# Linear attention's causal mask: from VectorE's eviction to mask matmuls and a rectified ScalarE eviction, with the FFN quantization in another place of VectorE's order

**Profile.** One profiled execution on the slowest core, in us unless ns is written; L12 is line 12 of the kernel. 1 busy time (PEld: TensorE's weight loads), 2 busy tenths in 40 slices (PEclk: granted clock), 3 DMA queues, 4 the chain that ended last, 5 costly groups with the idle time before them and its releaser, 6 DMA issues.

```text
span 305.0 us, 6570 instructions; the slowest of 8 cores (301.7 to 305.0 us)
## 1 busy us (share of the span) xinstructions
PE 237.1 (78%) x2498; PEld 149.1 (49%) x2498; DVE 211.8 (69%) x632; ACT 177.1 (58%) x347; POOL 122.2 (40%) x140
## 2 busy tenths in 40 slices
PE   0299645888987699979959484689869899688895
PEld 0144543665775467734844231233434456444674
DVE  2479389999998965652679999986895204764521
ACT  2559984256432478279455532463777984249940
POOL 7010923689664687457943900000000000336420
PEclk9999955597899599997989956555999999799999
DMA  5970486264000000000246463000000000000022
GB/s 135 279 231 3 115 232 208 86 192 142 3 2 0 6 0 2 6 1 1 104 134 176 143 193 82 2 2 1 4 3 4 1 2 2 0 0 2 0 71 69
DMA packets 14966, 20.16 MB, mean 66 GB/s; under 512 B 2072, under 2 KB 12632, under 8 KB 14936
## 3 DMA queue, kind: packets, MB, share of 16 engines
q1 hardware_dynamic: 13848, 18.70, 21.2%
q10 hardware_dynamic: 1088, 1.05, 1.0%
HBM read 13.32 MB, written 6.29 MB: 64 GB/s over the span
## 4 chain that ended last, share of the span: by engine, by line
PE 40%; DVE 37%; ACT 8%; issue 6%; POOL 5%; DMA 3%; SPq 1%; DVEq 0%; POOLq 0%; ACTq 0%
DVE bank L1107 12%; PE bank L1233 8%; PE bank L1326 7%; PE bank L1198 6%; PE bank L1220 5%; PE bank L1185 4%; DVE place L1065 3%; DMA kst<-wall 3%; PE bank L1176 2%; DVE stats L917 2%; ACT place L822 2%; DVE place L1009 2%; DVE mxs L1107 2%; POOL rstd L559 2%; DVE xlo L935 2%
## 5 line engine op out<-in xcount | busy, mean ns | idle before, releaser
L1107 DVE CUSTOM_DVE_ANT_0 bank<-bank,mask_qk 128x128 f32<-128x128 f32 (+3 forms) x128 | 58.3, 522 | 5.3 <-PE bank L1299 5.3
L822 ACT ACTIVATE place<-bank 128x512 f32<-128x512 f32 (+1 forms) x96 | 42.8, 549 | 14.2 <-PE bank L1316 14.0
L557 POOL TENSOR_TENSOR ve<-mv,epsc 128x4 f32<-128x4 f32 x8 | 1.9, 238 | 109.2 <-DVE mv L921 109.2
L622 POOL TENSOR_TENSOR place<-place 128x512 f16<-128x512 f32 x32 | 37.1, 1189 | 13.1 <-ACT place L772 12.0
L581 POOL TENSOR_TENSOR place<-place 128x512 f16<-128x512 f32 x22 | 25.3, 1156 | 14.9 <-ACT place L718 14.9
L772 ACT ACTIVATE place<-place 128x512 f16<-128x512 f32 x32 | 19.4, 629 | 19.6 <-DVE place L1065 19.6
L1233 PE MATMUL bank<-w2q,place 128*128 128x256 f16 x256 | 29.1, 273 | 0.9 <-DVE place L956 0.9
L1299 PE MATMUL bank<-kst,qst 48*128 48x384 f16 (+3 forms) x128 | 21.4, 375 | 10.5 <-DVE mxs L1107 9.0
L1233 PEld LDWEIGHTS bank<-w2q,place 128*128 128x128 f16 x256 | 24.9, 98 | 5.1 <-DVE place L956 1.2
L1176 PE MATMUL bank<-ident,place 128*128 128x128 f32 x64 | 11.9, 343 | 19.2 <-DVE place L929 17.5
L716 ACT ACTIVATE place<-bank,b1c 128x512 f32<-128x512 f32 x32 | 22.4, 700 | 7.2 <-PE bank L1220 5.3
(11 more groups left out here) (155 smaller groups left out, 533.3 us busy)
## 6 DMA issues: line engine op xcount, KB each, us to landing
by_row<-place SPq DMA_DIRECT2D x16, 128.0 KB, 5.0
qst<-by_row SPq DMA_DIRECT2D x4, 512.0 KB, 4.3
kst<-by_row SPq DMA_DIRECT2D x8, 256.0 KB, 5.0
by_dim<-place SPq DMA_DIRECT2D x8, 256.0 KB, 2.3
qst<-by_dim SPq DMA_DIRECT2D x8, 192.0 KB, 3.8
kst<-by_dim SPq DMA_DIRECT2D x8, 192.0 KB, 3.9
x<-x SPq DMA_DIRECT2D x4, 256.0 KB, 5.2
f_stage<-w1t SPq DMA_DIRECT2D x1, 1024.0 KB, 10.7
```

Of the source, the lines that this page charges most:

```text
L622: G.tensor_tensor(Q.alp[:, n % 2, k, :], am[:, k, :], Q.ahp[:, n % 2, k, :], ALU.subtract).then_inc(s["al"], 1)
L822: A.activation(Q.pf[2 * (n % PAIR_SLOTS) + r][:, S2_COL[k]:S2_COL[k] + S2_W[k]], bank_of(L2, ("S2", n, k, r))[:, 0:S2_W[k]], ACT.Exp, scal ...
L1107: V.tensor_tensor_reduce(scores, scores, mask_qk[:, S - keys:S], 1.0, MASKED, ALU.add, ALU.max, Q.mxs[:, head * NT + i:head * NT + i + 1]) ...
```

**Starting point.**

- median of three runs: 307.94 us (307.0 to 308.61)
- profiled execution: 307.12 us
- span of its slowest core in the trace: 305.0 us
- spans of the eight cores: 301.7 to 305.0 us
- TensorE busy: 237.1 us (78%)
- VectorE busy: 211.8 us (69%)
- ScalarE busy: 177.1 us (58%)
- GpSimd busy: 122.2 us (40%)
- chain that ended last: TensorE 40%, VectorE 37%, ScalarE 8%

**Reference program.**

```python
x = x + attn_a(layernorm(x))   # linear attention, 16 heads of 16 dims, causal, with 4 compressive memories
x = x + ffn(layernorm(x))      # 256 -> 1024 -> 256, relu, ternary weights
x = x + attn_b(layernorm(x))   # causal softmax attention with rotary positions
x = x + ffn(layernorm(x))      # the same FFN weights

def attn_a(h):
    sq, sk = elu(h @ w_q.T) + 1, elu(h @ w_k.T) + 1      # positive
    out_m  = (sq . memories) / (sq . memory_norms)       # four memories
    weights = softmax(mean over s of (sq . memory_norms))
    mem_out = sum over memories of out_m * weights
    local  = causal sum of (sq . sk) v / causal sum of (sq . sk)
    return (g * mem_out + (1 - g) * local) @ w_o.T

def quantize(W):                                         # of W1 and W2
    return clip(round(W / (mean(abs(W)) + 1e-5)), -1, 1)
```

**Patch.** Ahead of the products TensorE writes the mask into the two product banks, with four matmuls a step that add -1e30 above the diagonal. The products are then accumulated on top. ScalarE reads the banks with a rectifier and a scale and writes `am`, so the masked places become zero and the others, which are positive, are only scaled. VectorE no longer takes part between the products and `am`.

The quantization moves from sequence 0's chain on VectorE to the weights' chain, cut into pieces `QT`, `Q0`, `Q1` and `VB` that the order string places one by one. The matmul of the means (`GM`) moves behind the outputs of step 2 in sequence 0, and takes its bank there. The FFN's first product waits for the first weight alone and its second product for the rest. The order strings of all five engines are new.

```diff
 ORDER = {
...
 }
...
+GAMMA_AT = 2
 def jobs1(first):
...
-    jobs += [(("GM",), "quant", 1)] if first else []
...
+        if n == GAMMA_AT and first:
+            jobs += [(("GM",), "quant", 1)]
...
@@ ScalarE, chain(Q), linear attention, turn N{n} @@
+                        for k in range(2):
+                            act.wait_ge(s["a"], due(L1, "a", 2 * n + k + 1))
+                            if n >= 1:
+                                act.wait_ge(s["al"], due(L1, "al", 2 * (n - 1) + k + 1))
+                            A.activation(am[:, k, :], bank_of(L1, ("PR", n, k))[:, :], ACT.Relu,
+                                         scale=AS / QS).then_inc(s["am"], 1)
...
@@ VectorE, weights() @@
+                yield "QT"
+                dve.wait_ge(quant_sum, 1)
+                V.tensor_scalar(small[:, 2:4], bank_of(Q0.L1, ("GM",))[:, 0:2], 1.0 / (H * FF), Q_EPS,
+                                ALU.mult, ALU.add).then_inc(quant, 1)
...
+                for n, w in enumerate((w1q, w2q)):
+                    yield f"Q{n}"
+                    dve.wait_ge(quant, 3 + 2 * n)
+                    V.tensor_scalar(f_tmp, f_stage[n], small[:, 6 + n:7 + n], None, ALU.is_lt).then_inc(quant, 1)
+                    dve.wait_ge(quant, 4 + 2 * n)
+                    V.scalar_tensor_tensor(w[:, :, :].rearrange("p a b -> p (a b)"), f_stage[n], small[:, 4 + n:5 + n],
+                                           f_tmp, ALU.is_gt, ALU.subtract).then_inc(quant, 1)
+                yield "VB"
...
@@ VectorE, chain(Q) @@
-                if Q is Q0:
-                    yield "QZ"
-                    quantize()
...
-                        for k in range(2):
-                            dve.wait_ge(s["a"], due(L1, "a", 2 * n + k + 1))
-                            if n >= 1:
-                                dve.wait_ge(s["al"], due(L1, "al", 2 * (n - 1) + k + 1))
-                            V.scalar_tensor_tensor(am[:, k, :].rearrange("p (c s) -> p c s", c=NT),
-                                                   bank_of(L1, ("PR", n, k))[:, :].rearrange("p (c s) -> p c s", c=NT), AS / QS,
-                                                   tri[:, :].rearrange("p (c s) -> p c s", c=1).broadcast_to([P, NT, P]),
-                                                   ALU.mult, ALU.mult).then_inc(s["am"], 1)
...
@@ TensorE, ffn(L) @@
-                            pe.wait_ge(quant, QUANT)
+                            pe.wait_ge(quant, QUANT - 2)
...
+                                    if m == 0:
+                                        pe.wait_ge(quant, QUANT)
...
                     into = take_both(L1, [("PR", n, r) for r in range(2)])
+                    if n == 0:
+                        pe.wait_ge(mask_const, 3)
+                    for first, cols in ((PARTS, slice(PARTS, P)), (0, slice(0, P))):
+                        for r, rows in enumerate(half_rows):
+                            width = cols.stop - cols.start
+                            T.matmul(into[r][:, :].rearrange("p (g q) -> p g q", g=NT)[:, :, 0:width],
+                                     eyes[rows, first:first + P],
+                                     mask_half[rows, cols].rearrange("p (g q) -> p g q", g=1)
+                                     .broadcast_to([PARTS, NT, width]), start=(first == PARTS), stop=False,
+                                     skip_group_check=True)
...
                             ins = T.matmul(into[r][:, g * P:(g + 1) * P], kst[rows, pair, cols], qst[rows, pair, cols],
-                                           start=True, stop=True)
+                                           start=False, stop=True, skip_group_check=True)
...
@@ TensorE, chain(Q) @@
+                    if n - 1 == GAMMA_AT and Q is Q0:
+                        yield "GM"
+                        into = take(L1, ("GM",))
+                        pe.wait_ge(f_sum, 2)
+                        pe.wait_ge(pool_const, ONES)
+                        T.matmul(into[:, 0:2], onesf[:, :], small[:, 0:2], start=True, stop=True).then_inc(quant_sum, 1)
```

More of the change, by code:

```diff
@@ L74 @@
     "pe": (
[L75 to L78, removed]
+        "101111000100110111001101100011010111011001101100110101001100111001010100101111000101100000100111"
+        "111010101110100000100110100001110101101010101101110101010010110111000110101100110011001101101001"
+        "100101100100110100111010001100110011001010100110010010011000100100010010011111011000010100011000"
+        "0"
     ),
     "dve": (
-        "11ww10w01w10ww0100001000000101ww0010110010001001010001000110100110100110001011011111111111010110"
-        "000010010011100100010011011010001001110111011100111010101110101001010110010110110110100100001011"
-        "0101110100011011011"
+        "0w110w1ww11011www0w00011101110000011101101010110w1010w11001110101101010w00001001011111011w011001"
+        "100111011000101011011100010001011000101010101001101010101011000100100001011111101010000010101100"
+        "00101111000010010010101"
     ),
     "act": (
-        "ww1www110101w000010000w11w101100000w101010101001w00100101001100011101010101010011000111110101110"
-        "100000101000111111011110001001010101101010100110110101010100101011101010100110001101100111000010"
-        "100100011111011011"
+        "ww101w0ww1111w0www00110101111w000010101101000110110110011010101010101001010111101111000010100001"
+        "011111100111000000010001111011101010101101010100101001110101101011010110010010001100000011001111"
+        "001111000000001010"
     ),
     "pool": (
-        "w1000101101000000101110100101101001010000001111011111100010111w100010011001111"
+        "w0111101000111101000101011010100101111111110001000000011101000011110100w110000"
     ),
     "sync": (
-        "1wwwww0wwww0w01w101001011010101"
+        "01wwwwwwwwww101w011010101001010"
     ),
@@ L910, in weights @@
                         assert step[0] == MEMS, step
+                yield "QT"
+                dve.wait_ge(quant_sum, 1)
+                V.tensor_scalar(small[:, 2:4], bank_of(Q0.L1, ("GM",))[:, 0:2], 1.0 / (H * FF), Q_EPS,
+                                ALU.mult, ALU.add).then_inc(quant, 1)
+                dve.wait_ge(quant, 1)
+                V.tensor_scalar(small[:, 4:6], small[:, 2:4], 0.5, None, ALU.mult).then_inc(quant, 1)
+                V.tensor_scalar(small[:, 6:8], small[:, 2:4], -0.5, None, ALU.mult).then_inc(quant, 1)
+                for n, w in enumerate((w1q, w2q)):
[6 more added lines that the diff above has]
+                yield "VB"
+                dve.wait_ge(quant, QUANT)
+                for V_of in seqs:
+                    of_heads = V_of.vb[:, :, 0:NH * VB].rearrange("p c (h w) -> p c h w", w=VB)
+                    V.memset(of_heads[:, :, :, D], 1.0).then_inc(dve_const, 1)
+                    V.memset(V_of.vb[:, :, NH * VB:NH * VB + 32 - VB], 1.0).then_inc(dve_const, 1)
             def chain(Q):
@@ L968, in heads_low @@
                                     ALU.subtract).then_inc(s["ol"], 1)
[L970 to L990, removed]
                 def combine(n):
@@ L1057, in chain @@
                 for n in range(10):
-                    if n < 8:
-                        yield f"N{n}"
-                        for k in range(2):
-                            dve.wait_ge(s["a"], due(L1, "a", 2 * n + k + 1))
-                            if n >= 1:
-                                dve.wait_ge(s["al"], due(L1, "al", 2 * (n - 1) + k + 1))
-                            V.scalar_tensor_tensor(am[:, k, :].rearrange("p (c s) -> p c s", c=NT),
-                                                   bank_of(L1, ("PR", n, k))[:, :].rearrange("p (c s) -> p c s", c=NT), AS / QS,
-                                                   tri[:, :].rearrange("p (c s) -> p c s", c=1).broadcast_to([P, NT, P]),
-                                                   ALU.mult, ALU.mult).then_inc(s["am"], 1)
                     if 1 <= n < 9:
@@ L1343, in chain @@
                     rows(L1, ("V", j), Q.xh, Q.xlo, AV, "v")
[L1344 to L1349, removed]
                 for c in range(NT - 1):
```

**Outcome.** Run time went down by 2.5%.

The changed kernel takes 299.9 us (median of four runs, 299.11 to 300.24) against 307.63 us of the kernel before beside it: a ratio of 0.9747, 95% interval 0.9719 to 0.9774, so 2.5% or 7.8 us faster. In some executions some of the cores run at a lower TensorE clock: the ratios leave out most of these executions, averages over six or four cores leave out such cores, and where a median and a ratio differ, the ratio is used.

The account below looks back on a forecast made before the run. The prediction took VectorE to bound the kernel where the change acts, about 40 to 118 us. Winning 5 us from the quantization and some 4 us from the shorter stretch gave 307.9 - 9 = 299.0 us, range 292 to 307.

Parts of the forecast that it names:

- the second attention and the last FFN, expected to win nothing: After the linear attention: the FFN and second attention were expected to start 9 us earlier and keep their length.
- VectorE bounds the linear attention before: Linear attention, about 40 to 118 us: VectorE was taken as the limit, busy 43.21 of 45 us between 50 and 95.
- The quantization ahead of the first chunks is worth 5 us: Start of the linear attention: moving VectorE's 7.4 us quantization behind the first chunks wins 5 us; keys and values must still arrive.
- The shorter stretch is worth only 4 us, since TensorE and ScalarE take over as the limit: Stretch 50 to 95 us: VectorE falls to about 33 us, TensorE rises to about 43, ScalarE to about 41; some 4 us won.
- The mask matmuls were put at 8 us: Linear attention: TensorE gains 64 mask matmuls of 256 columns, about 8 us of work.
- The prediction had GpSimd near 35 us of its stretch: Stretch 50 to 95 us: GpSimd stays near 35 of 45 us with its subtractions of 1189 ns.
- The two terms add to 9 us, and the rest keeps its length: Whole kernel: 5 us from the quantization and some 4 us from the shorter stretch; FFN and second attention keep their length.
- The way to the other side, 311 us, with ScalarE late and TensorE waiting for banks,: Linear attention: ScalarE, late with eviction and copy, makes TensorE wait; the 5 us are eaten, ending at 311; slower given 0.16.

**Why the time came out as predicted, and which steps did not hold.**

The prediction was 299.0 us, range 292 to 307, and 299.9 us was measured, 7.8 us faster than the kernel before. That the total was met so closely was luck. The 9 us forecast were 5 us from the place of the FFN's quantization and 4 us from a shorter linear attention; the rest of the kernel was expected to keep its length. The first term came out at 4.0 us, the second at 0.4 us, and the second attention and the last FFN, expected to win nothing, won 3.8 us; the first FFN between them took 0.3 us longer.

So the gain has two causes of about the same size. In the first half the linear attention begins 4.0 us earlier (first product at 44.8 instead of 48.8 us), because VectorE's quantization no longer stands ahead of it; and it does not get longer with the quantization inside it, because VectorE no longer evicts the masked products. In the second half the new order of the instructions takes 149.3 us where the old one took 153.1 us. The runs, averaged over the cores, in us, where the linear attention is counted from the first product of the sequence that runs ahead (the leading one) to the way out of the other (the trailing one), and the last column from the trailing sequence's way out of the first FFN to the end:

```
                                             first    linear     from first
                                             product  attention  FFN to end
kernel before                                48.8     70.7       153.1
changed kernel                               44.8     70.3       149.3
  mask back on VectorE (6 cores)             45.2     80.0       149.9
  quantization back ahead                    49.8     70.4       150.0
  without the mask matmuls                   44.7     69.9       149.1
  GpSimd's subtractions cut (4 cores)        45.2     65.3       152.2
  ScalarE's copies cut                       45.1     69.6       149.6
changed work in the old order                50.2     80.9       152.9
old work in the new order (6 cores)          49.3     78.9       150.2
```

- **VectorE bounds the linear attention before.** Right, as far as the runs show it. It was busy 43.21 of 45 us there; after the change 32.53. With the mask alone put back on VectorE in the changed kernel it was busy 41.84 us, the linear attention took 80.0 us instead of 70.3, and the kernel took 8.6 us longer (ratio 1.0027 against 0.9747).
- **The quantization ahead of the first chunks is worth 5 us.** Right within the noise. The first products began 4.0 us earlier than before; with the quantization alone put back ahead of them they began 5.0 us later again, and the kernel took 4.6 us longer (ratio 0.9896).
- **The shorter stretch is worth only 4 us, since TensorE and ScalarE take over as the limit.** This step failed. The linear attention kept its length, 70.3 against 70.7 us, and the new limit is neither of the two. The 4 us did not follow from the prediction's own figures either: it put TensorE at about 43 of 45 us, as full as VectorE had been with 43.21. Measured were 40.82 us for TensorE, and 32.93 us for ScalarE, which it put at about 41. The mask matmuls were put at 8 us, as 64 of 256 columns, while half of them have 512. Yet without them the time stayed the same (ratio 0.9775, interval 0.9693 to 0.9857), although TensorE's busy time between 30 and 118 us was 3.4 us shorter (68.1 us on the average of the cores, 71.5 us with them). With ScalarE's copies cut to 32 columns nothing was won. With GpSimd's subtractions cut to 32 columns the linear attention took 65.3 us and the kernel 296.2 us. The subtractions need 1.25 us each, four for a step of both sequences, and GpSimd was at work 23.61 of 25 us in the middle of the linear attention. The prediction had GpSimd near 35 us of its stretch, which was right (36.30), and passed over it because it did not grow. Here the engine that stayed as it was became the limit when the one ahead of it was relieved. TensorE's granted clock rose too in this stretch (0.79 to 0.89); no run changes the clock alone, but with TensorE's work not the limit it is an unlikely cause.
- **The two terms add to 9 us, and the rest keeps its length.** This failed. Undone one at a time in the changed kernel, the two parts add to 13.2 us, and the whole change brought 7.8. The difference is the order, which the prediction gave no term of its own. The old work's linear attention took 70.7 us in its own order and 78.9 us in the changed kernel's; the changed work's took 70.3 us in its own and 80.9 us in the old one. As whole kernels both mixtures were slower than the kernel before: 316 us (ratio 1.0258) for the old work in the new order, 320 us (ratio 1.039) for the changed work in the old order. Work and order can't be priced apart here, as each order was fitted to its work, so the 8.6 and 4.6 us hold for the changed kernel's order alone. The orders of these runs were only adapted, not searched again.
- **The second half.** Its 3.8 us are mostly the order's. From the first FFN's output to the end it took 152.9 us with the changed work in the old order and 150.2 us with the old work in the new order, against 153.1 us before; so 2.9 us follow the order and not the work, and the last 0.9 us are open. Put into the kernel before by itself, that part of the order took 150.2 us as well and gave a ratio of 0.9931 (0.9895 to 0.9968), 2.1 us, as the first half became 1.6 us longer.
- **The way to the other side, 311 us, with ScalarE late and TensorE waiting for banks,** did not come about in the changed kernel. The changed work did lose, and more (320 us), in the old order. There GpSimd's subtractions waited 18.6 us for ScalarE's copies on one core, where they wait 5.6 us in the changed kernel, and no engine was full; whether that wait is what cost the time was not tested.

Of the 8 us, then, some 4 are the quantization's new place, paid for with the room that VectorE gained by the mask's move, in a linear attention that GpSimd's subtractions keep at 70 us; and some 4 are the second half's, of which 2.1 us (1.0 to 3.2) showed when its order was changed alone.

**What to carry to other kernels.**

When the fullest engine is relieved, list how busy every other engine is in that stretch, those whose work does not change too: here GpSimd, with 34.62 of 45 us before, was the next limit, and a run that shortened one group on it showed this at once. Measure the stretch itself from its first to its last instruction: a total that is met can hide one term that did not come and another that nobody counted. A change that comes with a new instruction order is two changes: compare the parts of the kernel whose work did not change, since a gain there points to the order. To price a part by undoing it, keep in mind that the order around it was made for the other state.

**What was not expected of the hardware.**

VectorE's quantization and GpSimd's subtraction hold each other up. In the kernel before, the quantization ran while GpSimd stood idle, and its compare and select took 1.29 and 2.35 us. In the changed kernel those of the first weight run in the middle of GpSimd's work. VectorE's timeline there, on core 7 (start, us):

```profile
77.21 1.73 DVE L933 TENSOR_SCALAR vb<-f_stage,small 128x2048 f16<-128x2048 f32 x1
78.98 3.12 DVE L935 SCALAR_TENSOR_TENSOR w1q<-f_stage,small,vb 128x2048 f16<-128x2048 f32 x1
```

And GpSimd's subtraction on that core in three short stretches, at 71.5, 78.2 and 80.5 us (busy us, mean ns):

```profile
L626 POOL TENSOR_TENSOR place<-place 128x512 f16<-128x512 f32 x1 | 1.2, 1156 | 0.0
```

```profile
L626 POOL TENSOR_TENSOR place<-place 128x512 f16<-128x512 f32 x1 | 2.1, 2140 | 0.0
```

```profile
L626 POOL TENSOR_TENSOR place<-place 128x512 f16<-128x512 f32 x1 | 3.2, 3198 | 0.0
```

The same subtraction takes 1.16 us ahead of the quantization, 2.14 us beside the compare and 3.20 us beside the select. The last one starts at 79.92 us, the select ends at 82.10 us, and 1.02 us later the subtraction is done, about its length: it seems to have run when the select had finished. With GpSimd's subtractions cut short, the same select took 2.35 us again on all eight cores. So the quantization, moved to where VectorE had room, took about 3 us from the engine that had become the limit (2.14 + 3.20 - 2 x 1.16), and TensorE stood still for 1.55 us behind the subtraction of 2.14 us. What this costs the kernel isn't shown: with the quantization back ahead of the linear attention, that took 70.4 us all the same. The Trainium skill, on its page "SBUF — State Buffer", section "SBUF: two separate sides", says that VectorE and GpSimd share a pair of ports as an exclusive lock, which an instruction of VectorE with two SBUF inputs, or in a mode that uses both ports, holds to its end; the trace agrees, with the 3.20 us of a subtraction of 1.16 us behind the select.
